# Attention and table-lookup feed-forward on eight cores: another order for the ramp, the second batch's projections, the first lookups, the seam and the tail

### Which function is being tuned?

```python
# x, ctx: (16, 256, 512); per batch item 256 channels, 512 positions; 16 heads of 16 channels
q = Wq @ layernorm(x) + bq ; k = Wk @ ctx + bk ; v = Wv @ ctx + bv
dot  = einsum('hdt,hds->hts', q, k) / 4
mask = m[:, None] * m[None, :]
dot  = mask * dot - (1 - mask) * 1e6
x = x + einsum('hts,hds->hdt', softmax(dot) * mask, v)
w = lut[idx]                       # 16-entry table; gate, up (1376 x 512), down (512 x 1376)
x = x + down(silu(gate(layernorm(x))) * up(layernorm(x)))
```

### Which lines change?

Ramp. The mask's rows are loaded on ScalarE's DMA queue instead of GpSimd's; VectorE takes the statistics of x ahead of the mask arithmetic, and the lookup table's small operations move behind the projections; the eight diagonals are made by ScalarE; the second-half projections of k, q and v are made in halves between steps, with extra matmuls on zeros (`KEEP`) after the first projections. The mask rows are written to DRAM by GpSimd's queue, and the second half's v is projected in turn 4.

Turns. Steps 8 to 19 are spread over turns 0 to 8; 4 lookups stand in turns 0 to 7 and the other 62 in turns 8 to 62; q, k and v of the second batch's first half are projected in turns 9, 11 and 13 (before: v, q, k in 4, 7, 9). The maxima's rows go to `qs` by GpSimd's queue, one turn after the maxima (the first ones by SyncE's), and those of quarter 1 of the first batch are taken one turn later.

Seam and tail. The first group's statistics, normalisation and transposes stand inside turns 23 to 27, the copies out of PSUM are VectorE's, and the last value products come behind the first gate tile. A down product waits for its own hidden tile only, and the very last down tile is made, added and stored in two column halves.

```diff
-FIRST_GROUPS = 6
+FIRST_GROUPS = 4
-WARM = 32
+WARM, KEEP = 28, (0, 3, 5)
-FIRST_STEPS = ((8,), (9,), (10, 11), (12, 13), (14, 15))
-NEXT_JOBS = {4: "v", 7: "q", 9: "k", 19: "v", 23: "q", 25: "k"}
-MAX_TURNS = (5, 13, 21, 29)
-LOOK_TURN = [1 + n * (B * TURNS - 3) // (LOOKS - 1) for n in range(LOOKS)]
+FIRST_STEPS = ((8,), (9,), (10,), (11, 12), (13, 14), (15,), (16,), (17,), (18, 19))
+EARLY = 6
+V_LATE = 4
+NEXT_JOBS = {9: "q", 11: "k", 13: "v", 19: "v", 23: "q", 25: "k"}
+MAX_TURNS = ((6, 13, 21, 29), (5, 13, 21))
+FIRST_LOOKS = (2, 4, 6, 7)
+LOOK_TURN = list(FIRST_LOOKS) + [8 + n * (B * TURNS - 10) // (LOOKS - len(FIRST_LOOKS) - 1) for n in range(LOOKS - len(FIRST_LOOKS))]
...
-HELD = [("k", 0, 1), ("q", 0, 1), ("v", 0, 0), ("v", 0, 1)]
+HELD = [("k", 0, 1), ("q", 0, 1), ("v", 0, 0)]
...
+    def max_rows(eng, n):
+        half, g2 = n % 4 // 2, n % 2
+        drained(eng, ("max", n // 4, n % 4))
+        for part in range(2):
+            eng.dma_start(qs[MAXROW + 4 * part:P:64, half, 2 * g2:2 * g2 + 2, :],
+                          mt[:, g2, part, :]).then_inc(max_in if n else max0_in, 16)
...
         def _(sp):
-            sp.wait_ge(mparts_rdy, 1)
-            sp.wait_ge(blank_out, 16)
-            ...                                  # the 10 writes of mask_rows
             for j in range(REPS):
                 spread_words(sp, j)
-            max_rows(0, 0, 0)
             sp.wait_ge(hold_done, 2)
             load_rows(1)
+            max_rows(sp, 0)
             stack(0, 2, 0)
...
-                    if turn in (6, 14, 22):
-                        s = turn // QTURNS + 1
-                        max_rows(b * 4 + s, s // 2, s % 2)
-                    if turn == 30 and not last:
-                        max_rows(b * 4 + 4, 0, 0)
-                    if turn == 24 and last:
+                    if turn == 18 and last:
                         load_group(0)
...
         def _(pool):
-            pool.wait_ge(ones_set, 1)
-            for b in range(B):
-                pool.dma_start(num[b:P:32, 0, :], mask[b, :, :].to_broadcast([4, T])).then_inc(mask_in, 16)
...
+            pool.wait_ge(mparts_rdy, 1)
+            pool.wait_ge(mlow_rdy, 1)
+            pool.wait_ge(blank_out, 16)
+            ...                                  # the 10 writes of mask_rows
...
+                    if turn - 1 in MAX_TURNS[b]:
+                        max_rows(pool, b * 4 + MAX_TURNS[b].index(turn - 1) + 1)
...
         def _(act):
+            def make_diagonals():
+                act.wait_ge(diag_set, 1)
+                ...                              # 8 activations, diag <- eye * lutw
+            load_weight("k", 0)
+            act.wait_ge(ones_set, 1)
+            for b in range(B):
+                act.dma_start(num[b:P:32, 0, :], mask[b, :, :].to_broadcast([4, T])).then_inc(mask_in, 16)
+            load_weight("q", 0)
...
         def _(dve):                              # order of the ramp
-            table_scale()
-            mask_parts()
-            table_pick()
-            norm_stats(0)
-            table_parts()
-            full(("mask", 0, 0))
-            ...                                  # mcol <- transposed mask
-            normalise(0)
-            table_unscale()
-            table_weights()
+            table_pick()
+            table_weights()
+            norm_stats(0)
+            mask_high()
+            normalise(0)
+            mask_low()
             take_rows(0, 0, 0, "k")
+            table_scale()
             cut_high(("k", 0, 0), 0)
             ...
-                    if m == 27 and last:
-                        f_norm(0, 0)
-                    if m == 29 and last:
-                        parts(0, 0)
+                    if m == 23 and last:
+                        f_norm(0, 0)
+                    if m == 24 and last:
+                        parts(0, 0)
+                    if m == 27 and last:
+                        take_turned(0, 0)
...
         def _(pe):
+            keep_warm(WARM)
+            for n, e in enumerate(FIRST):
                 fill(e)
+                if n < len(KEEP):
+                    keep_warm(KEEP[n])
+                if e[0] == "step" and 1 <= e[2] <= 2 * len(HELD):
+                    held, piece = HELD[(e[2] - 1) // 2], (e[2] - 1) % 2
+                    ins = project(*held, pieces=(piece,))
...
+                    if m == 26 and last:
+                        pe.wait_ge(ring_out, len(BY_DVE))
+                        turn_rows(0, 0)
-            pe.wait_ge(ring_out, len(BY_DVE))
-            turn_rows(0, 0)
-            values(B - 1, 1, STEPS - 1)
...
                         ins.then_inc(done, 1)
+                        if n == 0 and i == 0 and base == GATE0:
+                            values(B - 1, 1, STEPS - 1)
+                            pe.wait_ge(exp_done, B * TURNS)
-                pe.wait_ge(ht_rdy, (n + 1) * (2 * IT))
                 for t in range(GTT):
+                    for cols in down_columns(n, t):
                         for i in range(IT):
+                            if t == 0:
+                                pe.wait_ge(ht_rdy, 2 * (n * IT + (i + 1)))
```

More of the change, by code:

```diff
@@ L87, in first_entries @@
     stacks = [(name, 0, s) for s in range(2) for name in ("ks", "qs")]
-    return [("mask", 0, 0), ("k", 0, 0), ("q", 0, 0)] + stacks[0:2] + steps + [("max", 0, 0)] + stacks[2:4]
+    return [("k", 0, 0), ("q", 0, 0)] + stacks[0:2] + steps + [("max", 0, 0), ("mask", 0, 0)] + stacks[2:4]
 def entries_of(b, m):
@@ L100, in entries_of @@
         made.append(("step", b + 1, m + LEAD - TURNS))
-    if m in MAX_TURNS and not (last and m == MAX_TURNS[-1]):
-        s = MAX_TURNS.index(m) + 1
+    if m in MAX_TURNS[b]:
+        s = MAX_TURNS[b].index(m) + 1
         made.append(("max", b + s // 4, s % 4))
+    if b == 0 and m == V_LATE:
+        made.append(("v", 0, 1))
     if m in NEXT_JOBS and not last:
@@ L150, in batches, with build @@
         body(b, b % 2, last=b == B - 1)
-def build(nc, x, ctx, mask, wq, bq, wk, bk, wv, bv, lut, idx, out):
+def build(nc, x, ctx, mask, wq, bqk, wk, wv, bv, lut, idx, out):
     xmid = nc.dram_tensor("xmid", [B, C, T], F32, kind="Internal").ap()
@@ L187, in layer @@
     o_sb = sb("o_sb", [P, 2, T])
+    with ExitStack() as early:
+        nz = sb_in(early, "nz", [P, 2, T])
     num = sb("num", [P, 2, T])
+    mz = nz[:, 1, :]
     rows2 = sb("rows2", [P, 2, T])
@@ L341, in group_rows, with down_place, down_columns @@
         return a[n, :, :].rearrange("(t p) f -> p t f", p=P)
+    def down_place(t, cols):
+        return ps_g[:, 1, 0:T // 2] if cols.start else ps_d[:, t % 2, cols]
+    def down_columns(n, t):
+        return [slice(0, T)] if (n, t) != (NG - 1, GTT - 1) else [slice(0, T // 2), slice(T // 2, T)]
     NSTACK = 16 * 2 * SLOTS
@@ L488, in body @@
                 for turn in range(TURNS):
-                    if turn == 2 * (1 - b):
+                    if turn == 0:
                         stack(b, 3, b * TURNS)
+                    if turn == V_LATE + 1 and not last:
+                        filled(sp, ("v", 0, 1))
+                        load_context(1, 1)
                     if turn in (2, 10, 18, 26):
                         gather(b, turn // QTURNS)
-                    if turn in (6, 14, 22):
-                        s = turn // QTURNS + 1
-                        max_rows(b * 4 + s, s // 2, s % 2)
-                    if turn == 12 and not last:
+                    if turn == 14 and not last:
                         stack(b + 1, 0, b * TURNS + QTURNS)
@@ L515, in _ @@
                 for t in range(GTT):
[L516 to L520, removed]
+                    for c, cols in enumerate(down_columns(n, t)):
+                        sp.wait_ge(f_res_rdy, n * GTT + (t + 1) + c)
+                        settle(sp, settled)
+                        sp.dma_start(out[n, t * P:(t + 1) * P, cols], res[:, t, cols]).then_inc(f_stored[t], 16)
+            sp.wait_ge(f_stored[0], 16 * NG)
+            sp.wait_ge(f_stored[1], 16 * (NG + 1))
         @block.gpsimd
@@ L539, in _ @@
             slot3 = msel.rearrange("p o (h d s) -> p o h d s", h=2, s=SLOTS + 1)
-            for side, rows, row in ((0, slice(0, 2), 0), (0, slice(2, 4), 32), (1, slice(0, 4, 2), 64),
+            for side, rows, row in ((0, slice(0, 2), 0), (0, slice(2, 4), 64), (1, slice(0, 4, 2), 32),
                                     (1, slice(1, 4, 2), 96), (1, slice(14, 16), 2)):
@@ L577, in _ @@
                 spread_mask(pool, 0, s)
-            for k in range(5, FIRST_GROUPS + IDXS):
+            for k in range(FIRST_GROUPS, FIRST_GROUPS + IDXS):
                 load_indices(k)
             mask_values(0, 0, 0)
-            mask_values(0, 0, 1)
+            for cuts, e in enumerate(HELD[:2]):
+                cut_low(pool, e, 2 + cuts)
             def send_inverse(b, half):
@@ L631, in body @@
                         load_tm(b, par)
-                    if turn == 5 and not last:
```

(114 more changed lines are left out.)

108 lines of the change are left out of this document (51 added, 57 removed).

### What does the profiler show before the change?

One profiled execution on the slowest core, in us unless ns is written; L12 is line 12 of the kernel. 1 busy time (PEld: TensorE's weight loads), 2 busy tenths in 40 slices (PEclk: granted clock), 3 DMA queues, 4 the chain that ended last, 5 costly groups with the idle time before them and its releaser, 6 DMA issues.

```text
span 322.0 us, 6075 instructions; the slowest of 8 cores (315.4 to 322.0 us)
## 1 busy us (share of the span) xinstructions
PE 283.0 (88%) x2421; PEld 144.9 (45%) x2421; DVE 199.8 (62%) x330; ACT 148.8 (46%) x215; POOL 70.3 (22%) x104
## 2 busy tenths in 40 slices
PE   8648978599988899996999969999899989999895
PEld 3215453343332433331333323323688845888642
DVE  1685899858795697883688947738065470344400
ACT  1016065244886486773779748787611102111100
POOL 7031313031331222536112430015024000000000
PEclk9956999779999999997799989999999999999999
DMA  5541968516379552779666735341121100000000
GB/s 123 158 132 43 320 204 279 182 34 198 93 256 298 174 186 94 253 166 332 198 197 205 241 103 166 143 121 56 50 69 43 58 0 35 33 2 0 2 32 33
DMA packets 22919, 42.74 MB, mean 133 GB/s; under 512 B 4612, under 2 KB 6604, under 8 KB 22892
## 3 DMA queue, kind: packets, MB, share of 16 engines
q1 hardware_dynamic: 16316, 27.81, 26.2%
q0 software_dynamic: 4768, 13.63, 15.1%
q10 hardware_dynamic: 1808, 0.93, 1.2%
HBM read 16.84 MB, written 2.51 MB: 60 GB/s over the span
## 4 chain that ended last, share of the span: by engine, by line
PE 62%; DVE 17%; issue 6%; ACT 5%; DMA 5%; SPq 4%; POOL 0%; DVEq 0%
PE ps_j L1110 12%; PE ps_g L1255 9%; PE ps_u L1255 9%; PE ps_d L1267 9%; PE ps_o L1178 7%; DVE mx L859 5%; PE ps_s L1118 5%; DVE onehot L870 4%; PE ps_t L1118 3%; ACT probs L718 3%; DMA num<-mask 2%; DMA qs<-mt 2%; PE ps_s L1096 2%; PE ps_s L1091 2%; SPq L388 2%
## 5 line engine op out<-in xcount | busy, mean ns | idle before, releaser
L859 DVE TENSOR_REDUCE mx<-ps_s 128x2 f32<-128x1024 f32 x64 | 77.5, 1220 | 32.1 <-PE ps_s L1118 32.0
L1110 PE MATMUL ps_j<-onehot,diag 128*32 128x512 fp8e4 (+1 forms) x1056 | 71.6, 393 | 10.5 <-DVE onehot L870 6.9
L718 ACT ACTIVATE probs<-ps_t 128x1024 f32<-128x1024 f32 x64 | 65.4, 1022 | 30.9 <-PE ps_t L1118 30.0
L870 DVE TENSOR_SCALAR onehot<-spread,bits 128x1024 uint32<-128x1024 uint32 (+1 forms) x66 | 50.6, 773 | 8.1 <-PE ps_j L1110 6.2
L723 ACT ACTIVATE w<-ps_j 128x512 f16<-128x512 f32 (+1 forms) x66 | 39.0, 591 | 23.8 <-PE ps_j L1110 23.1
L1110 PEld LDWEIGHTS ps_j<-onehot,diag 128*32 128x32 f16 x1056 | 23.3, 97 | 46.8 <-issue 17.1
L553 POOL DMA_DIRECT2D idx_sb<-idx x33 | 20.4, 620 | 95.5 <-ACT words L405 95.3
L1178 PE MATMUL ps_o<-probs,vt 128*17 128x512 f32 x256 | 34.0, 605 | 0.3
L1118 PE MATMUL ps_t<-qs,ks 64*128 64x512 f32 x128 | 29.3, 455 | 5.0 <-DMA qs<-mt 2.8
L769 ACT ACTIVATE sil<-ps_g,scales 128x256 f32<-128x256 f32 (+1 forms) x22 | 10.4, 473 | 49.7 <-PE ps_g L1255 49.7
L1255 PE MATMUL ps_g<-xt,w 128*128 128x256 f16 (+1 forms) x264 | 32.4, 273 | 0.9 <-ACT xt L757 0.9
(11 more groups left out here) (135 smaller groups left out, 227.0 us busy)
## 6 DMA issues: line engine op xcount, KB each, us to landing
spread<-words SPq DMA_DIRECT2D x64, 256.0 KB, 4.3
idx_sb<-idx POOLq DMA_DIRECT2D x32, 256.0 KB, 3.8
qs<-qp SPq DMA_DIRECT2D x12, 128.0 KB, 3.8
ks<-kp SPq DMA_DIRECT2D x12, 128.0 KB, 4.3
xn<-x SPq DMA_DIRECT2D x2, 512.0 KB, 5.4
cm<-ctx SPq DMA_DIRECT2D x2, 512.0 KB, 7.1
num<-o_sb SPq DMA_DIRECT2D x32, 32.0 KB
rows<-x POOLq DMA_DIRECT2D x4, 256.0 KB, 2.9
```

Source lines behind the costliest of these rows:

```text
L718: act.activation(probs[:, g % 2, 2 * pp:2 * pp + 2, :], ps_t[:], ACT.Exp, scale=0.25).then_inc(exp_done, 1)
L859: dve.tensor_reduce(mx[:, s % 2, col:16:8], place_of(("step", b, n)), X, ALU.max).then_inc(ring_out, 1)
L870: ins = dve.tensor_scalar(onehot[:, k % 2, t, :, 0:n], half, (3, 1)[t], bits16[:].bitcast(U32), (ALU.logical_shift_left, ALU.logical_shift ...
L1110: ins = pe.matmul(ps_j[Q * g:Q * g + Q, 0:wide], diag[:, part, e, :], ones[:, e // 2:2 * wide:2], start=e == 0, stop=e == LQ - 1)
```

### What were the times without the change?

| | us |
|---|---|
| time, median of 3 runs (lowest to highest) | 325.49 (325.22 to 326.5) |
| time of the profiled execution | 323.8 |
| span of its slowest core, which the page shows | 322.0 |
| spans of its cores | 315.4 to 322.0 |
| TensorE matmul busy in the span | 283.0 (88%) |
| VectorE busy | 199.8 (62%) |
| ScalarE busy | 148.8 (46%) |
| GpSimd busy | 70.3 (22%) |

### What was predicted before the run?

TensorE was taken to set the end, the change acting where it waits or runs at a lower clock. Ramp 9, first turns 1, seam 3 and feed-forward 5.5 sum to 18.5, so 307, rounded to 308 us; range 300 to 317.

### What happened to the run time?

Change in run time: +4.2%.

The changed kernel took 338.72 us (median of 4 runs) where the kernel before took 325.36: the ratio is 1.0425, with a 95% interval of 1.0324 to 1.0526. It is slower by about 13 us; 308 had been forecast.

A forecast was written before the change was run, and what follows sets the result against it.

The forecast's parts named there:

- The ramp, 9 us off the first turn's start: Before the first turn: statistics ahead of the mask start q about 6 us earlier, nearer 2 us long; 9 us off.
- The batch seam, "another queue for the rows should save about 3": Between the batches: TensorE idles 2.84 us for the maxima's rows and restarts slower; another queue saves about 3 us.
- the strongest way to slower: GpSimd's queue late with maxima's rows every quarter: 3 us wait, slow restart at seven borders, near 328; any slower 0.05.
- The first turns, net 1 us: First turns: spreading steps and lookups gains some 4 us, lookups pushed into TensorE-bound turns give back about 3; net 1.
- The three lookups pushed back: Three or so lookups pushed from the first turns into the TensorE-bound turns, giving back about 3 us.
- Relieving turns 0 to 8 of lookups and projections, 4 us: First turns: spreading steps and lookups removes VectorE's 2.74 us idle in turn 4 and relieves VectorE, some 4 us.
- The feed-forward stage, 5.5 us: Feed-forward: ScalarE's copy and dispatch leave the path, about 2 us; last-hidden-tile waits go, 3; split last tile, perhaps 0.5.
- The gap before the down products: Feed-forward: the 1.5 us wait for the last hidden tile goes in both groups, 3 us.
- The split last tile: End of the feed-forward stage: splitting the last tile gives perhaps 0.5 us.

### Why was the prediction wrong?

The kernel became slower, 338.7 against 325.4 us, mainly for two reasons, each of which was undone by itself. The rows of maxima, which TensorE needs before it may start a quarter's turns, were moved to GpSimd's queue and stand there behind the store of the residual: with SyncE's queue alone put back the kernel took 327.8 us, and with the queue kept and only the store moved behind the rows 324.8. And the lookups were packed into fewer turns: with the old table alone put back it took 326.0. With SyncE's queue and the old table together it took 318.2 us, 2% faster than before the change. By the mean of the cores the ramp gave 8.8 us and the last stage 3.8, and the turns between them lost 26.9: 8.4 in turns 8 to 17, 5.7 at the seam between the batches, 10.4 in turns 32 to 63 and 2.3 in the others.

- **The ramp, 9 us off the first turn's start: right.** It measured 8.8 (46.8 to 38.0, mean of the cores), with q projected at 12.0 instead of 18.6 and in 1.96 instead of 3.75 us.
- **The batch seam, "another queue for the rows should save about 3": wrong, and the first failed step.** A new queue was taken for an empty one. GpSimd issues its DMAs in the order of its program, and the residual's store stood ahead, waiting 6.04 us for a DMA of its own: the rows were ready at 142.46 and issued at 151.97. The step from turn 31 to 32 grew from 6.1 to 11.8 us. This was named as the strongest way to slower, with 3 us at each of seven borders. It happened at two of them, with more: at the seam, and before turn 48, where TensorE waited 4.97 us on the slowest core. With 0.05 for any slower outcome it was rated far too low, although the program order could be read from the code.
- **The first turns, net 1 us: wrong, and the second failed step.** The three lookups pushed back were priced at 1 us each, their own time on TensorE. A turn with two lookups costs more: the second waits for ScalarE to empty the only buffer, and the lookup of the next turn for one-hot rows that VectorE makes only then, behind that turn's maxima. Turns 38 to 40 took 10.3 us instead of 5.6, the dearest case; turns 15, 23 and 54 grew by 1.7 to 1.9 each. Seven turns take two now, four did before. With the old table turns 38 to 40 take 5.6 again, and turns 17 to 31 and 48 to 63 together 5.1 us less than in the changed kernel.
- **The projections moved into turns 9, 11 and 13: priced at nothing, and the third failed step.** The forecast counted a gain where the second batch's projections left the first turns, and no cost where they landed. There they take 1.98, 1.98 and 2.05 us of TensorE, the last after a wait of 1.11 for VectorE. With the rows and the table undone turns 8 to 17 still took 29.8 us instead of 24.0, and 24.0 again when the projections were put back too: 5.8 of the 8.4 us lost there.
- **Relieving turns 0 to 8 of lookups and projections, 4 us: nothing came.** They took 32.4 us instead of 32.0. VectorE's idle time for a projection in turn 4 was to go, but the first batch's second v was put into the same turn, and that idle time is still 2.37 us, 2.74 before. TensorE's granted clock, on the slowest core, was 0.59 in the first 12 us of the turns, where it had been 1.00 before, so part of the work ran at the lower of its two levels. With both main causes undone, the projections put back to their old turns only moved 5 us from turns 8 to 17 into turns 0 to 8, and the total stayed (317.3 against 318.2). Part of the slow start there is GpSimd's, to which the change had moved two products that cut the low parts of k and q: with these back on VectorE as well, the kernel took 314.2 us and turns 0 to 8 went from 39.2 to 35.6. In the changed kernel itself that loss is smaller, because its first one-hot rows come later (one of VectorE's operations, a cut of the high part, takes 1.53 us there instead of 0.43); what else holds its first turns was not tried, and stays open.
- **The feed-forward stage, 5.5 us: right in kind, 3.8 in size.** From turn 63 to the end 97.4 became 93.6. The gap before the down products (1.5 and 1.4 us on the slowest core) went in both groups, and from the last scores to the first gate tile it took 0.4 us instead of 3.5. Against that, the first gate and up tiles took 31.2 us instead of 29.0 with the value products among them and a wait of 0.9 for VectorE. The split last tile gave nothing: from its group's first down product to the end 18.0 us, 17.8 before. The transposes were not free either: turn 58, where they stand now, took 3.5 us instead of 2.5.

The sum failed because gains were counted where an engine waited, and the moved work was given its bare duration where it landed, or none.

### What carries over to other kernels?

Before a transfer is moved to another engine's queue, read what stands ahead of it in that engine's program and what those instructions wait for; a late neighbour in program order costs as much as a slow queue, and moving the neighbour can be the better repair (324.8 us against 327.8 here). When work is spread over turns by a table, price a turn with two pieces by its buffer and by the engine that feeds it, not by the piece's own time. A stage that starts earlier is worth only what the stages behind it can take: compare the lead turn by turn, over all cores.

### What did the runs show of the hardware?

VectorE's one-hot operations read and write SBUF only. In the kernel with the rows, the table and the projections all put back, two of them took 5.21 us while GpSimd ran three products; with two of these products moved to VectorE they took 1.50 us, with only the last of GpSimd's mask product beside them. The first of the two was recorded from 38.60 to 43.15, and GpSimd's products followed one another from 39.09 to 42.59: it stood through all three. Over the 8 cores of that run, 420 of 528 one-hot operations met no GpSimd product, and none of these took more than 0.83 us; the eight that met the first low-part product took about 4.55 us each. In the changed kernel the same shows on one cut: 0.43 us for the first, 1.53 for the next, which began beside GpSimd's product:

```profile
37.85 0.43 DVE L853 TENSOR_SCALAR o_sb<-o_sb 128x512 uint32<-128x512 uint32 x1 [2.61 <-ACT o_sb L691]
38.35 1.26 POOL L431 TENSOR_TENSOR o_sb<-o_sb 128x512 f32<-128x512 f32 x1 [1.99 <-DVE o_sb L853]
38.37 1.53 DVE L853 TENSOR_SCALAR rows<-rows 128x512 uint32<-128x512 uint32 x1
```

The Trainium skill, in "SBUF — State Buffer", section "SBUF: two separate sides", says that VectorE's two-port operations and GpSimd's share one pair of ports as an exclusive lock, so that the later one blocks for the whole of the other's instruction. The traces agree with it in the main: the cut begins 0.02 us after GpSimd's product and ends 0.29 us after it, and the pair stretches by 3.8 us (5.21 less 1.41) where GpSimd's three products take 3.6. Two things they do not settle: the first one-hot operation is recorded 0.49 us before the first of the three products (GpSimd was then issuing a DMA, from 38.53 on), and it did not come in between products that followed one another.

At the seam of the changed kernel TensorE stood for 7.74 us. From its restart at 157.46 to 162.97 the granted clock was 0.51, the lower of its two levels (1.2 of 2.4 GHz): the first two-matmul score product took 0.79 us, where 0.50 and 0.40 are usual, and a lookup 1.90 instead of 1.05. With the store moved behind the rows the wait was 1.49 us, the clock behind it 1.00, and the same product took 0.50. The long wait was paid for twice.
